# Attention per image in 37-key tiles on quarters of the TensorE array

### Which function is being tuned?

```python
# 16 images of 3x96x96, cut into 36 patches of 16x16, plus a class token: T = 37 tokens, D = 256
x = einsum(patches, W_lin) + b_lin;  x = concat([cls, x]) + position_embeddings
# layer 0, attention on layernorm(x): 16 heads of 64, no scaling of the scores
q, k, v = x @ w_q, x @ w_k, x @ w_v
scores = einsum('bhqd,bhkd->bhqk', q, k) + position_bias        # 37 x 37 for each image and head
attn = softmax(scores);  ctx = einsum('bhqk,bhkd->bhqd', attn, v);  y = ctx @ w_o
# then a residual, a mixture of 7 experts (top 2) and one shared expert on layernorm(x), and
# layer 1: a gated recurrence along the tokens and a gated feed-forward, each with a residual
```

### What was edited?

Scores: 16 tiles of 37x37 a pass, one for each image and head, in place of 8 of 74x74. Each has one of two head halves as its 64 contraction rows and one of two halves of the array's columns (partitions 0 to 36 or 64 to 100 of the result), so that a tile uses a quarter of the array. The softmax runs on 101 partitions (27 of them a gap) and 8 groups of 37 elements, in place of 74 partitions and 8 groups of 74. Transposes: 4 of 101x111, over zeroed gap columns between the groups. Contexts: 16 tiles of 64x37, with a contraction over 37 or 47 rows in one of two row halves, in two PSUM banks that each pass now uses both of. The value projection keeps its number of matmuls, with 111 rows (three images) in each in place of 74. The bias holds 37 keys a head, with no mask; GpSimd zeroes it and the score region at the start. VectorE takes the low part of the contexts before the sum, and TensorE waits for that of the pass before.

```diff
@@ -56,8 +56,10 @@
 NT = 640
 TT = NT // P
 T2 = 2 * T
-SC = 2 * PPC * T2
-MASK = -1e30
+RT = 64
+QR = RT + T
+VR = T2 + T
+SC = 8 * T2
 SLOTS = 256
 ST = SLOTS // P
 W1 = KD * HID
@@ -113,7 +115,7 @@
         kb = sb("k_buf", 2 * N)
         sreg = sb("s_region", 3072)
         ptb = sb("probs_T", 2 * 592)
-        bias = sb("bias_pair", HEADS * T2)
+        bias = sb("bias_pair", HEADS * T)
         stat = sb("softmax_stats", 3 * 3 * 8)
         pb = sb("params", PB)
         cb = sb("consts", CB)
@@ -140,7 +142,7 @@
 
         def v_half(pair, n):
 
-            return v_all[0:T2, pair * INNER + n * 512:pair * INNER + (n + 1) * 512]
+            return v_all[0:VR, pair * INNER + n * 512:pair * INNER + (n + 1) * 512]
 
         ctx_h, ctx_l = cr[:, 0:HP * N], cr[:, HP * N:2 * HP * N]
         HR = 4 * NC
@@ -248,6 +250,20 @@
         def unit(u):
             return (u // KH, u % KH) if u < KH else (1, u - KH + KH * C - FRONT if u < FRONT else u - FRONT)
 
+        def image(half, j, b, a):
+            return 8 * half + 4 * j + 2 * b + a
+
+        def tiles8(t):
+
+            return pat(sreg[0:QR, :], (t % 3) * SC, [T2, 8], [1, T])
+
+        def context_of(a, hp, c):
+
+            return pat(a, hp * N + c * NC, [4 * T, 2], [2 * T, 2], [1, 2 * T])
+
+        def context_banks():
+            return pat(ps[:, 4, :], 0, [2 * T, 2], [512, 2], [1, 2 * T])
+
         def v_bank(pair, n):
 
             return 2 * (pair % 2) + n if pair < PPC else 2 + n
@@ -285,10 +301,9 @@
             sp.dma_start(part(2).rearrange("p (k n) -> p k n", k=HP), rows(w_o, HP)).then_inc(d_w[2], 16)
 
             sp.wait_ge(s["bias_ev"], 2)
-            sp.wait_ge(s["mask_set"], 1)
+            sp.wait_ge(s["gap_set"], 1)
             for b2 in range(2):
-                sp.dma_start(pat(bias[b2 * T:(b2 + 1) * T, :], b2 * T, [T2, HEADS], [1, T]),
-                             bias_q[0:T, :].rearrange("p (h k) -> p h k", h=HEADS)).then_inc(s["d_bias"], 16)
+                sp.dma_start(bias[b2 * RT:b2 * RT + T, :], bias_q[0:T, :]).then_inc(s["d_bias"], 16)
 
             sp.dma_start(xrows[0:E * SLOTS, :].rearrange("(p r) n -> p (r n)", p=P).rearrange("p (a b) -> p a b", b=P),
                          pat(zero[:], 0, [0, E * SLOTS * D // P // P], [1, P])).then_inc(s["d_zero"], 16)
@@ -362,7 +377,8 @@
             g.memset(eps[:], EPS).then_inc(s["const_set"], 1)
             for a in (xnf, xh, xl):
                 g.memset(pat(a[:], N, [NT, KD], [1, NT - N]).bitcast(F32), 0.0).then_inc(s["pad_set"], 1)
-            g.memset(bias[0:T2, :], MASK).then_inc(s["mask_set"], 1)
+            g.memset(bias[0:QR, :], 0.0).then_inc(s["gap_set"], 1)
+            g.memset(sreg[0:QR, 0:3 * SC], 0.0).then_inc(s["gap_set"], 1)
 
             def half_low(n, e):
 
@@ -383,14 +399,14 @@
             for t in range(2 * HP + 1):
                 if t < 2 * HP:
                     pool.wait_ge(s["maxed"], t + 1)
-                    sc = pat(sreg[0:T2, :], (t % 3) * SC, [T2, 8], [1, T2])
-                    g.tensor_tensor(sc, sc, pat(stat[0:T2, :], (t % 3) * 24, [1, 8], [0, T2]),
+                    sc = tiles8(t)
+                    g.tensor_tensor(sc, sc, pat(stat[0:QR, :], (t % 3) * 24, [1, 8], [0, T]),
                                     ALU.subtract).then_inc(s["shifted"], 1)
                 if t >= 1:
                     u = t - 1
                     pool.wait_ge(s["recip"], u + 1)
-                    sc = pat(sreg[0:T2, :], (u % 3) * SC, [T2, 8], [1, T2])
-                    g.tensor_tensor(sc, sc, pat(stat[0:T2, :], (u % 3) * 24 + 16, [1, 8], [0, T2]),
+                    sc = tiles8(u)
+                    g.tensor_tensor(sc, sc, pat(stat[0:QR, :], (u % 3) * 24 + 16, [1, 8], [0, T]),
                                     ALU.mult).then_inc(s["normed"], 1)
                 if 4 <= t < 8:
                     r = slice(2 * W1 + (t - 4) * W1 // 4, 2 * W1 + (t - 3) * W1 // 4)
@@ -546,7 +562,7 @@
 
             def v_evac(pair):
                 act.wait_ge(s["v_mm"], 2 * pair + 1)
-                a.activation(v_half(pair, 0), ps[0:T2, v_bank(pair, 0), :], ACT.Copy).then_inc(s["v_ev_act"], 1)
+                a.activation(v_half(pair, 0), ps[0:VR, v_bank(pair, 0), :], ACT.Copy).then_inc(s["v_ev_act"], 1)
 
             for pair in range(PPC):
                 v_evac(pair)
@@ -576,8 +592,8 @@
                     act.wait_ge(s["pt_mm"], v + 1)
                     if v >= 2:
                         act.wait_ge(s["ctx_mm"], v - 1)
-                    a.activation(pat(ptb[0:T2, :], (v % 2) * SC, [SC // 2, 2], [1, SC // 2]),
-                                 pat(ps[0:T2, 2, :], 0, [512, 2], [1, SC // 2]), ACT.Copy).then_inc(s["pt_ev"], 1)
+                    a.activation(pat(ptb[0:VR, :], (v % 2) * NC, [T, 8], [1, T]),
+                                 pat(ps[0:VR, 2, :], 0, [RT, 8], [1, T]), ACT.Copy).then_inc(s["pt_ev"], 1)
                 if t + 2 < 2 * HP:
                     q_evac(t + 2)
                     k_evac(t + 2)
@@ -586,16 +602,14 @@
                     w_high(2, W1)
                 if t < 2 * HP:
                     act.wait_ge(s["shifted"], t + 1)
-                    sc = sreg[0:T2, (t % 3) * SC:(t % 3 + 1) * SC]
-                    a.activation(sc, sc, ACT.Exp).then_inc(s["expd"], 1)
+                    a.activation(tiles8(t), tiles8(t), ACT.Exp).then_inc(s["expd"], 1)
                 if t < 2:
                     v_evac(PPC + 2 * t)
                     v_evac(PPC + 2 * t + 1)
                 if t >= 2:
                     act.wait_ge(s["ctx_mm"], v + 1)
                     hp, c = v // 2, v % 2
-                    a.activation(ctx_h[:, hp * N + c * NC:hp * N + (c + 1) * NC], bank(4 + v % 2, NC),
-                                 ACT.Copy).then_inc(s["ctx_hi"], 1)
+                    a.activation(context_of(ctx_h, hp, c), context_banks(), ACT.Copy).then_inc(s["ctx_hi"], 1)
 
             act.dma_start(rcb, rconst).then_inc(s["d_rc"], 16)
 
@@ -906,43 +920,41 @@
             norm(0)
             def v_evac(pair):
                 dve.wait_ge(s["v_mm"], 2 * pair + 2)
-                v.tensor_copy(v_half(pair, 1), ps[0:T2, v_bank(pair, 1), :]).then_inc(s["v_ev_dve"], 1)
+                v.tensor_copy(v_half(pair, 1), ps[0:VR, v_bank(pair, 1), :]).then_inc(s["v_ev_dve"], 1)
 
             for pair in range(PPC):
                 v_evac(pair)
 
             dve.wait_ge(s["d_bias"], 32)
+            dve.wait_ge(s["gap_set"], 2)
             for t in range(2 * HP + 3):
                 if t < 2 * HP:
                     hp = t // 2
-                    sc = sreg[0:T2, (t % 3) * SC:(t % 3 + 1) * SC]
                     dve.wait_ge(s["sc_mm"], t + 1)
                     if t >= 3:
                         dve.wait_ge(s["pt_mm"], t - 2)
-                    v.tensor_tensor(pat(sc, 0, [PPC * T2, 2], [T2, PPC], [1, T2]),
-                                    pat(ps[0:T2, 0, :], 0, [512, 2], [T2, PPC], [1, T2]),
-                                    pat(bias[0:T2, :], 2 * hp * T2, [T2, 2], [0, PPC], [1, T2]),
+                    v.tensor_tensor(pat(sreg[0:QR, :], (t % 3) * SC, [4 * T2, 2], [T2, 4], [1, T]),
+                                    pat(ps[0:QR, 0, :], 0, [512, 2], [T, 4], [1, T]),
+                                    pat(bias[0:QR, :], 2 * hp * T, [T, 2], [0, 4], [1, T]),
                                     ALU.add).then_inc(s["sc_ev"], 1)
                     dve.wait_ge(s["sc_ev"], t + 1)
-                    v.tensor_reduce(stat[0:T2, (t % 3) * 24:(t % 3) * 24 + 8], sc.rearrange("p (g k) -> p g k", g=8),
+                    v.tensor_reduce(stat[0:QR, (t % 3) * 24:(t % 3) * 24 + 8], tiles8(t),
                                     AX.X, ALU.max).then_inc(s["maxed"], 1)
+                if t >= 3:
+                    u = t - 3
+                    hp, c = u // 2, u % 2
+                    dve.wait_ge(s["ctx_hi"], u + 1)
+                    sub(context_of(ctx_l, hp, c), context_banks(), context_of(ctx_h, hp, c)).then_inc(s["ctx_lo"], 1)
                 if 1 <= t <= 2 * HP:
                     u = t - 1
-                    sm, rc = (stat[0:T2, (u % 3) * 24 + 8 * k:(u % 3) * 24 + 8 * k + 8] for k in (1, 2))
+                    sm, rc = (stat[0:QR, (u % 3) * 24 + 8 * k:(u % 3) * 24 + 8 * k + 8] for k in (1, 2))
                     dve.wait_ge(s["expd"], u + 1)
-                    v.tensor_reduce(sm, pat(sreg[0:T2, :], (u % 3) * SC, [T2, 8], [1, T2]),
-                                    AX.X, ALU.add).then_inc(s["summed"], 1)
+                    v.tensor_reduce(sm, tiles8(u), AX.X, ALU.add).then_inc(s["summed"], 1)
                     dve.wait_ge(s["summed"], u + 1)
                     v.reciprocal(rc, sm).then_inc(s["recip"], 1)
                 if t < 2:
                     v_evac(PPC + 2 * t)
                     v_evac(PPC + 2 * t + 1)
-                if t >= 3:
-                    u = t - 3
-                    hp, c = u // 2, u % 2
```

(51 more changed lines are left out.)

### What does the profiler show before the change?

The page is one execution under the profiler, slowest core; times in us unless marked ns, Lnnn a source line. Parts: engine busy times, 40 slices in busy tenths (PEclk is TensorE's granted clock), DMA queues, the critical chain, the costliest instruction groups (busy, mean ns, idle before and its releaser), DMA issues.

```text
span 380.0 us, 6794 instructions
## 1 busy us (share of the span) xinstructions
PE 345.6 (91%) x2836; PEld 317.5 (84%) x2836; DVE 226.7 (60%) x347; ACT 202.4 (53%) x322; POOL 166.5 (44%) x102
## 2 busy tenths in 40 slices
PE   7989999999999949999999999999999969668795
PEld 6866767998898939999999999999999969457594
DVE  2773334766764675338675757575665783537586
ACT  4652333765653562374665666656565572245492
POOL 2140022686563160273756556565655888100031
PEclk9998999999999996999999999999999996989898
DMA  8830590003000252037574647464748232100001
GB/s 288 338 106 13 157 304 3 3 3 112 2 2 2 66 186 97 16 107 252 173 222 142 222 154 218 153 223 158 227 155 311 91 112 54 31 4 2 0 3 64
DMA packets 32534, 45.36 MB, mean 119 GB/s; under 512 B 2898, under 2 KB 21410, under 8 KB 32370
## 3 DMA queue, kind: packets, MB, share of 16 engines
q1 hardware_dynamic: 29250, 39.84, 31.9%
q0 software_dynamic: 1200, 3.03, 2.8%
q10 hardware_dynamic: 2048, 1.99, 1.7%
HBM read 38.80 MB, written 5.88 MB: 118 GB/s over the span
## 4 chain that ended last, share of the span: by engine, by line
PE 72%; DVE 12%; ACT 5%; issue 5%; POOL 3%; DMA 2%; SPq 1%; DVEq 0%; ACTq 0%
PE ps L1325 20%; PE ps L1327 19%; PE ps L1326 19%; PE ps L1480 3%; PE ps L1350 2%; DMA w_stage<-in_w_v 2%; PE ps L1357 2%; PE ps L1439 2%; PE ps L1454 2%; DVE c_region L845 2%; POOL s_region L387 2%; POOL s_region L393 2%; DVE xn_lo L845 1%; DVE s_region L922 1%; DVE softmax_stats L927 1%
## 5 line engine op out<-in xcount | busy, mean ns | idle before, releaser
L1325 PE MATMUL ps<-c_region,w_hi 128*128 128x256 f32 (+2 forms) x320 | 94.7, 296 | 3.1 <-DVE c_region L845 2.7
L1327 PE MATMUL ps<-c_region,w_lo 128*128 128x256 f32 (+2 forms) x320 | 92.1, 288 | 0.0
L1326 PE MATMUL ps<-c_region,w_hi 128*128 128x256 f32 (+2 forms) x320 | 92.1, 288 | 0.0
L370 POOL TENSOR_TENSOR w_lo<-w_stage,w_hi 128x1024 fp32r<-128x1024 f32 x16 | 47.7, 2984 | 53.3 <-ACT w_hi L605 53.3
L1325 PEld LDWEIGHTS ps<-c_region,w_hi 128*128 128x128 f32 x320 | 61.3, 192 | 5.4 <-DVE c_region L845 4.2
L1326 PEld LDWEIGHTS ps<-c_region,w_hi 128*128 128x128 f32 x320 | 61.3, 191 | 0.1
L1327 PEld LDWEIGHTS ps<-c_region,w_lo 128*128 128x128 f32 x320 | 61.1, 191 | 0.0
L845 DVE TENSOR_TENSOR c_region<-s_region,c_region 128x512 fp32r<-128x512 f32 (+1 forms) x44 | 50.2, 1141 | 16.1 <-ACT c_region L729 15.4
L1325 PE MATMUL ps<-xn_hi,w_hi 128*128 128x296 f32 x152 | 49.6, 326 | 6.8 <-DVE xn_lo L845 3.4
L605 ACT ACTIVATE w_hi<-w_stage 128x1024 fp32r<-128x1024 f32 (+1 forms) x43 | 51.8, 1213 | 4.1 <-DVE v_region L1177 3.4
L1326 PE MATMUL ps<-xn_lo,w_hi 128*128 128x296 f32 x152 | 47.8, 315 | 0.0
(11 more groups left out here) (163 smaller groups left out, 666.7 us busy)
## 6 DMA issues: line engine op xcount, KB each, us to landing
w_stage<-in_w_gate SPq DMA_DIRECT2D x17, 512.0 KB, 3.7
w_stage<-in_w_up SPq DMA_DIRECT2D x17, 512.0 KB, 4.9
w_stage<-in_w_down SPq DMA_DIRECT2D x8, 1024.0 KB, 5.5
expert_rows<-zeros SPq DMA_DIRECT2D x1, 1792.0 KB, 13.8
expert_out<-v_region ACTq DMA_DIRECT2D x7, 256.0 KB, 5.0
v_region<-in_patches SPq DMA_DIRECT2D x3, 576.0 KB, 6.0
v_region<-expert_rows SPq DMA_DIRECT2D x1, 1536.0 KB, 8.3
v_region<-in_w_l SPq DMA_DIRECT2D x1, 1280.0 KB, 7.4
```

What stands on the lines that cost most here:

```text
L370: g.tensor_tensor(piece(wl, n), piece(ws, n), piece(wh, n).bitcast(F32), ALU.subtract).then_inc(lo_e[n], 1)
L1325: mm(o, a_h, b_h, start=start, stop=False)
L1326: mm(o, a_h, b_l, start=False, stop=False)
L1327: return mm(o, a_l, b_h, start=False, stop=stop)
```

### How fast was the old version?

| | |
|---|---|
| median of three runs | 379.77 us (379.34 to 379.81) |
| profiled execution | 382.23 us, span 380.0 us |
| TensorE matmul (PE) busy | 345.6 us, 91% |
| weight loads (PEld) busy | 317.5 us, 84% |
| VectorE (DVE) busy | 226.7 us, 60% |
| ScalarE (ACT) busy | 202.4 us, 53% |
| GpSimd (POOL) busy | 166.5 us, 44% |
| mean granted TensorE clock | 0.965 of full |

### What was predicted before the run?

TensorE was taken to bound the attention stage. A middle gain of 0.42 us a pass, 6.7 us over sixteen, plus about 0.5 us from the first and last passes, led to 372.6 us, range 366.5 to 379.5.

### Faster or slower?

Faster: a run takes 3.3% less time than it did.

The changed kernel took 368.15 us (median of ten runs, 366.48 to 370.02); the kernel before took 380.77 us (ten runs, 379.17 to 383.26). The ratio is 0.9665, with a 95% interval of 0.9633 to 0.9697: 12.6 us less. The profiled execution has a span of 367.7 us.

A forecast was written before the change was run, and what follows sets the result against it.

The forecast's parts named there:

- TensorE bounds the attention stage: Attention passes: TensorE busy 8.14 us of an 8.20 us window holding two passes, so other engines' savings count only at waits.
- the prediction's sum: Sixteen attention passes: 0.42 us less each on TensorE, 6.7 us, plus about 0.5 us from the first and last passes.
- other engines' savings count only in the first and last passes: VectorE's and GpSimd's softmax work, 296 elements in place of 592, shortens only those passes, about 0.5 us.
- The four-quarter estimate: Attention matmuls: all four array quarters overlap, a group of four costing about one instruction's load; 0.78 us less a pass, 12 us.
- The row-halves-only estimate: Attention matmuls: only the two row halves overlap; scores 0.7, contexts 1.05 us, 0.05 to 0.1 us less a pass, 1 us.
- The predicted 372.6 us: Whole kernel: forecast time, taking the middle between full four-quarter overlap and row halves only, 0.42 us less a pass.
- the lower case: Attention passes: the lower kernel time of the two overlap cases, all four quarters overlapping, 12 us less over sixteen passes.
- The rival, a fixed price of 36 ns an instruction: Scores and contexts: small tiles don't overlap, 1.15 us each, 0.47 us more a pass, about 387.5 us; chance of slower 0.14.

### Why was the prediction right?

The main cause of the 12.6 us is that the small attention matmuls now overlap on TensorE. With the same tiles issued one quarter of the array after the other, so that only neighbours at a border between quarters can overlap, the kernel took 383.25 us, 1.0067 times the kernel before on the same chip, and a pass took 4.19 us. With the quarters mixed it is 368.15 us, 0.9665 times before, and 3.22 us a pass; the kernel before needs 4.06 us. The rest of the change (masked half gone, half as many elements in the softmax) is all there in the quarter-by-quarter kernel and gained nothing there.

- **That TensorE bounds the attention stage** held. With the softmax chain of the old kernel cut to half the keys, a pass fell from 4.06 to 3.98 us only, and the kernel took 379.27 us against 381.58 (ratio 0.9964, interval 0.992 to 1.0008). The 0.07 us a pass, about 1 us in all, is TensorE's waiting for GpSimd, which the prediction's sum left out.
- **That other engines' savings count only in the first and last passes** held, but for that 1 us, for the old pass and not for the new one. With TensorE at 3.22 us, a full-length softmax chain (3.87 us from the add of one pass to the transposes of the pass before it, as VectorE and GpSimd take their work in that order) is the longer of the two: the changed kernel with its softmax over 74 columns took 375.71 us, 3.63 us a pass. Half of the 0.83 us a pass that the change gains would be lost without the shorter chain. The prediction left this out. It did no harm, since the change shortens both.
- **The four-quarter estimate** was 0.45 us for scores, 0.6 us for contexts and 0.35 us for transposes, 0.78 us less a pass and 12 us in all. Measured: 0.62 us for contexts and 0.42 for scores where each stands alone, 0.41 us for transposes, and 0.83 us less a pass, of which about 0.07 us was the waiting for GpSimd. Its reason, that a group of four costs about one instruction, did not hold: a context instruction in one quarter after another took 42 ns, and a group of four mixed took 77 ns. No row stood behind the 0.6 us, so its closeness is partly luck. The Trainium skill, TensorEngine Tiling (Array Packing), section Key Properties, says that "Different tiles can execute LdWeights and Matmul in parallel"; this trace agrees, with 19 ns a context instruction mixed against 42 ns quarter by quarter.
- **The row-halves-only estimate** was mis-sized. It gave 1 us of gain in all, with contexts at 1.05 us and scores at 0.7 us. With only row halves alternating, the kernel took 371.66 us and a pass 3.39 us, 0.67 us less than before. Contexts alone took 0.86 us there, scores alone 0.59, and both in a row about 1.2, since the first scores start while the last contexts run. From one quarter after the other to alternating row halves a pass gains 0.80 us (4.19 to 3.39), and mixing the column halves too adds only 0.17. By products that stand alone, however, column halves are worth 0.41 us (0.24 for contexts, 0.17 for scores) beside 0.84 for row halves. In the row-halves order the contexts' last column half runs beside the scores' first one, so some of that gain is there already. The old contexts contract over 74 rows and so span both row halves; with 37 or 47 rows each fits into one. That two of them then run side by side, at 27 ns an instruction where the old ones took 61 for 74 columns, is what had been undervalued.
- **The predicted 372.6 us** is the middle between these two estimates, 0.42 us less a pass. No mechanism gives that value: the outcome is the four-quarter case, for which the same sum gives 366.8 us. The number lies close because the choice was split and the lower case was the true one.
- **The rival, a fixed price of 36 ns an instruction** as in the bias matmuls, would have given 387.5 us (its own terms, 0.47 us more a pass, give 387.3). Even with the quarters one after the other, the 64 instructions of contexts and scores took 31 ns each, and 14 to 18 ns (0.90 to 1.14 us for 64) with the quarters mixed. The same page of the Trainium skill, section Instruction Overhead, gives "~60 cycle overhead" for a matmul. That would be an estimated 25 ns at 2.4 GHz, and contexts at 0.62 us for 32 instructions, 19 ns each, show that it isn't added up over tiles that overlap.

How the 0.83 us splits can be read from the passes in which one product stands alone: contexts fell from 0.97 to 0.62 us, scores from 0.69 to 0.42, transposes from 0.50 to 0.41, and 0.07 us was waiting, 0.78 us together; 0.05 us is left over. What stays open: whether it is the row half or the PSUM bank that lets neighbours overlap, since in every order tried the two alternate together; and what alternating column halves alone would give, which no run tried.

### What carries over to other kernels?

If a small matmul contracts over more than half of the rows only because two problems were stacked, splitting it can pay although it doubles the instructions, provided that neighbours in program order alternate between the row halves (here also between two PSUM banks). The order decides whether there is a gain at all: here it was 4% of the kernel, some 15 us, between the best and the worst of three orders of identical tiles. When the bounding engine gets 20% faster, compare the dependent chain beside it with the new period: in the kernel before, the softmax chain from the add to the transposes took 4.02 us (65.73 to 69.75) and all but hid behind a pass of 4.06; at 3.87 us it did not hide behind 3.22.

### What was not expected of the hardware?

- An fp32 instruction costs less than its weight columns suggested. With 64 weight columns and 37 moving ones, one quarter after the other, it took 42 ns; a transpose with 74 of both took 62 ns, and scaling that by the weight columns had given 54. The old context instruction, with 64 weight columns and 74 moving ones, took 61 ns.
- Tiles of different products overlap as well. With only the row halves alternating, the first scores start while contexts still run, as the timeline has it:

```profile
73.80 0.81 PE L1495 MATMUL ps<-probs_T,v_region 37*64 37x37 f32 x28
74.42 0.23 PE L1453 MATMUL ps<-k_buf,q_buf 64*37 64x37 f32 x2
74.44 0.23 PE L1495 MATMUL ps<-probs_T,v_region 37*64 37x37 f32 x2
```

Contexts and scores have the same split of the array there, and the contexts (line 1495) end in the other column half than the one in which the scores (line 1453) begin. Alone the two took 0.86 and 0.59 us, in a row 1.21 and 1.15. With one quarter after the other, records of the two lines alternate from 89.06 us on, and the pair took 1.97 us where alone they took 1.36 and 0.93.
